# Decaying attention staggered by one group, and a selective scan with eight output buffers

## The diff under test

In the attention the pairs give way to a stagger of one group: each iteration does the first half of group g + 1 and the second half of group g. On TensorE an iteration is projections of g + 1, scores of g, values of g + 1, sums of g. The denominator's sum and the numerator's sums lie in other PSUM banks than before (banks 2 and 3 of the group's four). The reciprocal on VectorE becomes a logarithm and an exponential on ScalarE. In the scan there are eight output buffers instead of four (four of them in space beside the weights), the product of step size and input is made for the next group in the middle of this one, with two buffers, and gating, projection, skip term and sums of the group come later: gating after the scan of state 2, projection at states 3 and 4, skip and first sum at state 7, and from there two sums per state until they have caught up.

```diff
 # attention, TensorE (products, values, scores, sums keep their matmuls)
+            def both(g, j):
+                products(g + 1, 1 - j)
+                scores(g, j)
+                values(g + 1, 1 - j)
+                sums(g, j)
...
+    def summed(j, c, p):
+        bank, at = (3, N) if c and p == 3 else (2, c * N + p * PAIR)
+        return ps(j, bank)[0:P, at:at + PAIR]
...
 # attention, ScalarE: step is exp, exp, ln, exp and the copy of the values
+            def inverse(g, j):
+                act.wait_ge(S["sums"], g + 1)
+                nc.scalar.activation(s[f"den{j}"], ps(j, 3)[0:P, 0:N], ACT.Ln, bias=m.eps[0:P, 1:2]).then_inc(S["den"], 1)
+                act.wait_ge(S["den"], g + 1)
+                nc.scalar.activation(s[f"den{j}"], s[f"den{j}"], ACT.Exp, scale=-1.0).then_inc(S["recip"], 1)
+            def both(g, j):
+                step(g + 1, 1 - j)
+                inverse(g, j)
...
 # attention, VectorE
-                    nc.vector.tensor_scalar(s[f"den{j}"], ps(j, 3)[0:P, 0:N], 1e-6, None, ALU.add)
-                    nc.vector.reciprocal(s[f"den{j}"], s[f"den{j}"]).then_inc(S["recip"], 1)
+            def both(g, j):
+                gates(g + 1, 1 - j)
+                mask(g, j)
+                decays(g + 1, 1 - j)
+                scaled(g + 1, 1 - j)
+                divide(g, j)
...
 # scan
-    C, W, YS, OWN, HALF_S = DI // 128, DI // 128 * N, 4, 2, STATES // 2
+    C, W, YS, OWN, HALF_S = DI // 128, DI // 128 * N, 8, 2, STATES // 2
...
 # scan, TensorE, state q of group i
-                    if q == 1 and not first:
-                        out(i - 1, 0)
...
-                    if q == 0 and not first:
+                    if q == 1 and not first:
                         add(i - 1, STATES - 1)
-                    if q == 1 and not first:
-                        out(i - 1, 1)
-                    if q == 2:
+                    if q in (3, 4) and not first:
+                        out(i - 1, q - 3)
+                    if q == 7:
                         skip(i, first)
                         add(i, 0)
-                    if q == 3:
-                        add(i, 1)
-                    if q == 4:
-                        add(i, 2)
-                    if q >= 4:
+                    if 8 <= q < 14:
+                        add(i, 2 * q - 15)
+                        add(i, 2 * q - 14)
+                    if q >= 14:
                         add(i, q - 1)
...
 # scan, ScalarE: the move out from before the exponentials of states 4, 5 to behind those of 5, 6
-                    if q in (4, 5) and not first:
-                        move(i - 1, q - 4)
...
+                    if q in (5, 6) and not first:
+                        move(i - 1, q - 5)
...
 # scan, GpSimd
-                nc.gpsimd.tensor_tensor(s["dtx"], dt[:, :, span(i, N)], xc[:, :, span(i, N)],
-                                        ALU.mult).then_inc(S["dtx"], 1)
-                pool.wait_ge(S["dtx"], i + 1)
...
-                    if q == 8 and not first:
+                    if q == 8 and not final:
+                        inputs(i + 1, 1 - parity)
+                    if q == 12 and not first:
                         add(i - 1)
...
 # scan, VectorE
-                    if q == 1 and not first:
+                    if q == 2 and not first:
                         gated(i - 1)
```

More of the change, by code:

```diff
@@ L541, in decay_attention_block, with staggered @@
     r4 = lambda a, k: a.rearrange("p (a b) -> p a b", a=k)
+    def summed(j, c, p):
+        bank, at = (3, N) if c and p == 3 else (2, c * N + p * PAIR)
+        return ps(j, bank)[0:P, at:at + PAIR]
+    def staggered(engine, first, both, last):
+        first(0, 0)
+        with engine.Fori(0, GROUPS // 2 - 1) as i:
+            both(2 * i, 0)
+            both(2 * i + 1, 1)
+        both(GROUPS - 2, 0)
+        last(GROUPS - 1, 1)
     with nc.Block() as block:
@@ L558, in _ @@
             pe.wait_ge(m.loaded, m.due)
[L559 to L568, removed]
-                    for p in range(4):
[L570 to L594, removed]
@@ new lines, in products, with values @@
+            def products(g, j):
+                for q, wt in enumerate((w["Wqk"], w["Wff"])):
+                    for c in range(2):
+                        last = nc.tensor.matmul(ps(j, q)[:, 0:N], wt[:, c, :], x[:, c, span(g, N)],
+                                                start=c == 0, stop=c == 1)
+                last.then_inc(S["products"], 1)
+            def values(g, j):
+                pe.wait_ge(S["copied"], g + 1)
+                pe.wait_ge(S["out"], g + 1)
+                for p in range(4):
+                    for c in range(2):
+                        last = nc.tensor.matmul(ps(j, 2 + p // 2)[0:PAIR, (p % 2) * D:(p % 2) * D + D],
+                                                s[f"x{j}"][:, c, p * PAIR:p * PAIR + PAIR], w["Wv"][:, c, :],
+                                                start=c == 0, stop=c == 1)
+                last.then_inc(S["values"], 1)
@@ new lines, in scores, with sums @@
+            def scores(g, j):
+                pe.wait_ge(S["qk"], g + 1)
+                for p in range(4):
+                    last = nc.tensor.matmul(ps(j, 0)[0:PAIR, p * PAIR:p * PAIR + PAIR],
+                                            s[f"k{j}"][:, p * PAIR:p * PAIR + PAIR],
+                                            s[f"q{j}"][:, p * PAIR:p * PAIR + PAIR], start=True, stop=True)
+                last.then_inc(S["scores"], 1)
+            def sums(g, j):
+                pe.wait_ge(S["masked"], g + 1)
+                pe.wait_ge(S["v_copied"], g + 1)
+                nc.tensor.matmul(ps(j, 3)[0:P, 0:N], m.ones[0:PAIR, 0:P],
+                                 s[f"score{j}"].rearrange("p a b -> p (a b)"), start=True, stop=True)
+                for c in range(2):
+                    for p in range(4):
+                        last = nc.tensor.matmul(summed(j, c, p), s[f"v{j}"][:, p, c * P:c * P + P],
+                                                s[f"score{j}"][:, p, :], start=True, stop=True)
+                last.then_inc(S["sums"], 1)
@@ L596, in _, with first, last @@
+            def first(g, j):
+                products(g, j)
+                values(g, j)
+            def both(g, j):
[3 more added lines that the diff above has]
+                sums(g, j)
+            def last(g, j):
+                scores(g, j)
+                sums(g, j)
+            staggered(pe, first, both, last)
         @block.scalar
@@ L599, in _ @@
             act.wait_ge(S["negb"], 1)
[L600 to L623, removed]
@@ new lines, in step @@
+            def step(g, j):
+                act.wait_ge(S["products"], g + 1)
+                nc.scalar.activation(s[f"forget{j}"], ps(j, 1)[:, 0:N], ACT.Exp, bias=s["negb"],
+                                     scale=-1.0).then_inc(S["e"], 1)
+                act.wait_ge(S["min"], g + 1)
+                nc.scalar.activation(s[f"neg{j}"], s[f"neg{j}"], ACT.Exp).then_inc(S["exp"], 1)
+                act.wait_ge(S["u"], g + 1)
+                nc.scalar.activation(s[f"forget{j}"], s[f"forget{j}"], ACT.Ln).then_inc(S["log"], 1)
+                act.wait_ge(S["clip"], g + 1)
+                nc.scalar.activation(s[f"cum{j}"], s[f"cum{j}"], ACT.Exp, scale=w["sign"]).then_inc(S["decay"], 1)
+                act.wait_ge(S["values"], g + 3)
+                for q in range(2):
+                    last = nc.scalar.activation(s[f"v{j}"][:, 2 * q:2 * q + 2, :],
+                                                r4(ps(j, 2 + q)[0:PAIR, 0:2 * D], 2), ACT.Copy)
+                last.then_inc(S["v_copied"], 1)
@@ new lines, in inverse @@
+            def inverse(g, j):
[6 more added lines that the diff above has]
+                inverse(g, j)
+            staggered(act, step, both, inverse)
@@ L629, in _ @@
             nc.vector.tensor_scalar(s["negb"], w["bf"], -1.0, None, ALU.mult).then_inc(S["negb"], 1)
[L630 to L672, removed]
-                    nc.vector.reciprocal(s[f"den{j}"], s[f"den{j}"]).then_inc(S["recip"], 1)
[L674 to L677, removed]
-                    last.then_inc(S["out"], 1)
@@ new lines, in gates @@
+            def gates(g, j):
+                dve.wait_ge(S["products"], g + 1)
+                nc.vector.tensor_scalar(s[f"neg{j}"], ps(j, 0)[:, 0:N], 0.0, None, ALU.min).then_inc(S["min"], 1)
+                dve.wait_ge(S["e"], g + 1)
+                nc.vector.tensor_scalar(s[f"forget{j}"], s[f"forget{j}"], 1.0, 1e6, ALU.add, ALU.min
+                                        ).then_inc(S["u"], 1)
+                dve.wait_ge(S["exp"], g + 1)
+                nc.vector.scalar_tensor_tensor(out=s[f"elu{j}"], in0=ps(j, 0)[:, 0:N], scalar=0.0,
+                                               in1=s[f"neg{j}"], op0=ALU.max, op1=ALU.add).then_inc(S["elu"], 1)
@@ new lines, in decays, with scaled @@
+            def decays(g, j):
+                dve.wait_ge(S["log"], g + 1)
```

(69 more changed lines are left out.)

## The program it belongs to

```python
q = (jax.nn.elu(x @ Wq) + 1.0) * scale
k = jax.nn.elu(x @ Wk) + 1.0
v = x @ Wv
forget = jax.nn.sigmoid(x @ Wf + bf)
log_f = jnp.log(jnp.clip(forget, 1e-06, None))
log_f_cum = jnp.clip(jnp.cumsum(log_f, axis=1), -20.0, 20.0)
exp_neg = jnp.exp(-log_f_cum)
exp_pos = jnp.exp(log_f_cum)
kv = k[..., :, None] * v[..., None, :]
cum_kv = jnp.cumsum(exp_neg[..., None] * kv, axis=1)
Mstate = exp_pos[..., None] * cum_kv
z = exp_pos * jnp.cumsum(exp_neg * k, axis=1)
numerator = jnp.einsum('blm,blmd->bld', q, Mstate)
denominator = jnp.einsum('blm,blm->bl', q, z)[..., None] + 1e-06
h = numerator / denominator
```

```python
A_bar = jnp.exp(dt_e * A)
Bu = dt_e * B_coef[:, :, None, :] * xc[..., None]
def step(hst, inp):
    Ab, bu, c = inp
    hst = Ab * hst + bu
    return (hst, jnp.einsum('bds,bs->bd', hst, c))
_, ys = jax.lax.scan(step, h0, (A_bar, Bu, C_coef))   # over the tokens of an image
y = y + xc * D_skip
y = y * jax.nn.silu(z)
x = residual + y @ w_out
```

## Where the time went without the edit

| what | value |
|---|---|
| time, median of 3 runs | 2731.86 us (2727.55 to 2739.22) |
| the profiled execution | 2728.09 us, span 2726.3 us |
| busy in the span: PE, DVE, ACT, POOL | 2216.0, 1295.8, 1074.7, 944.8 us |
| attention, 84.2 to 190.8 us: PE, DVE, ACT busy | 85.73, 54.23, 22.15 us |
| scan, 1377 to 1779 us: PE, DVE, ACT, POOL busy | 286.14, 365.84, 239.70, 330.28 us |

### One profiled run, no edit

One profiled execution on the slowest core, in us unless ns is written; L12 is line 12 of the kernel. 1 busy time (PEld: TensorE's weight loads), 2 busy tenths in 40 slices (PEclk: granted clock), 3 DMA queues, 4 the chain that ended last, 5 costly groups with the idle time before them and its releaser, 6 DMA issues. The chain is left out here.

```text
span 2726.3 us, 39098 instructions
## 1 busy us (share of the span) xinstructions
PE 2216.0 (81%) x10708; PEld 1468.3 (54%) x10708; DVE 1295.8 (48%) x2165; ACT 1074.7 (39%) x2327; POOL 944.8 (35%) x826
## 2 busy tenths in 40 slices
PE   7886897979998789897857777762999969993995
PEld 5663554434554557444423333341878747883884
DVE  2555612047886223216679999941111126773111
ACT  0325314256665222425666666541323224220332
POOL 0000301005662100000068888823434331554665
PEclk9778858978999889998879999965999979996997
DMA  4001201010000310100000000002555541001675
GB/s 139 19 16 34 63 1 58 13 49 1 0 0 1 96 51 0 36 4 10 5 1 0 0 0 0 0 26 68 177 159 170 149 110 45 9 10 37 173 180 139
DMA packets 88723, 139.66 MB, mean 51 GB/s; under 512 B 32749, under 2 KB 67431, under 8 KB 85324
## 3 DMA queue, kind: packets, MB, share of 16 engines
q1 hardware_dynamic: 67688, 121.05, 13.7%
q0 software_dynamic: 20960, 17.72, 4.2%
HBM read 113.07 MB, written 23.89 MB: 50 GB/s over the span
## 5 line engine op out<-in xcount | busy, mean ns | idle before, releaser
L3373 DVE TENSOR_TENSOR scratch<-scratch,psum 128x512 f32<-128x512 f32 (+1 forms) x116 | 73.9, 637 | 483.3 <-ACT scratch L3351 483.3
L2369 POOL TENSOR_TENSOR scratch<-scratch 128x864 f32<-128x864 f32 x128 | 257.5, 2014 | 30.8 <-DVE scratch L2423 27.9
L2423 DVE TENSOR_TENSOR_SCAN scratch<-psum,scratch 128x864 f32<-128x864 f32 x128 | 250.4, 1956 | 22.0 <-POOL scratch L2349 5.1
L1481 POOL TENSOR_TENSOR scratch<-full,scratch 128x576 f32<-128x576 f32 x96 | 134.8, 1405 | 267.2 <-ACT scratch L1437 244.0
L2322 ACT ACTIVATE psum<-full,rates 128x280 f32 (+1 forms) x384 | 170.4, 486 | 113.9 <-DVE scratch L2423 113.9
L3299 PE MATMUL psum<-scratch,full 128*128 128x256 f32 (+1 forms) x928 | 212.3, 372 | 0.0
L2248 PE MATMUL psum<-scratch,identity 128*128 128x512 f32 (+1 forms) x512 | 208.5, 532 | 0.0
L3299 PEld LDWEIGHTS psum<-scratch,full 128*128 128x128 f32 (+1 forms) x928 | 162.0, 188 | 39.2 <-issue 27.6
L3218 POOL DMA_INDIRECT scratch<-rows,scratch x108 | 103.6, 959 | 212.0 <-PE psum L3281 185.3
L3351 ACT ACTIVATE scratch<-psum 128x512 f32<-128x512 f32 (+1 forms) x116 | 64.6, 557 | 245.8 <-PE psum L3303 245.8
L3314 PE MATMUL psum<-full,scratch 128*128 128x192 f32 (+1 forms) x928 | 154.6, 326 | 0.0
(11 more groups left out here) (492 smaller groups left out, 4317.6 us busy)
## 6 DMA issues: line engine op xcount, KB each, us to landing
full<-a_w SPq DMA_DIRECT2D x24, 1152.0 KB, 5.0
full<-f_Wgu SPq DMA_DIRECT2D x22, 696.0 KB, 5.4
full<-a_w SPq DMA_DIRECT2D x24, 576.0 KB
full<-f_W SPq DMA_DIRECT2D x16, 576.0 KB, 4.0
full<-f_Wdown SPq DMA_DIRECT2D x22, 348.0 KB
sums<-zeros SPq DMA_DIRECT2D x24, 288.0 KB
scratch<-patches SPq DMA_DIRECT2D x8, 864.0 KB, 4.6
full<-sums SPq DMA_DIRECT2D x24, 288.0 KB, 5.9
```

The source lines that it names most:

```text
L1481: nc.gpsimd.tensor_tensor(s[f"b{p % 2}"], delta[:, part(p):part(p) + 1, span(i, N)].broadcast_to([128, 2, N]), s[f"bc{p % AHEAD}"], ALU.mu ...
L2369: nc.gpsimd.tensor_tensor(s[f"b{q % 2}"], s["dtx"], s[f"bc{q % 2}"].broadcast_to([128, C, N]), ALU.mult).then_inc(S["b"], 1)
L2423: nc.vector.tensor_tensor_scan(flat(s[f"h{q % 2}"]), a[q % 2], flat(s[f"b{q % 2}"]), 0.0, ALU.mult, ALU.add).then_inc(S["scan"], 1)
```

## Expected

TensorE was taken to bound the attention and VectorE the selective scan. Gains of 21 us in the attention and 10 us in the scan made 31 us off 2731.86, about 2701 us, range 2687 to 2717.

## Timing with the edit

Change in run time: +0.92%.

The changed kernel takes 2756.21 us (median of 5 runs, 2754.93 to 2765.05) against 2732.76 us before (5 runs): the ratio is 1.0092, 95% interval 1.0068 to 1.0117. It is slower by about 25 us, where 31 us less had been forecast. The profiled execution took 2765.05 us, the slowest of the five and 9 us over their median, so lengths read from its trace can be that much long in all.

A forecast was written before the change was run, and what follows sets the result against it.

The forecast's parts named there:

- VectorE should not meet: Selective scan: TensorE's sums become bunched two per state, but with eight buffers VectorE should not wait for them; no cost counted.
- the sign: Whole kernel: faster by over 0.5% was given 0.87, within 0.5% 0.10, slower 0.03.
- Idle time of some 10 us: Selective scan: a third of VectorE's 32 us idle time goes, from waits at group boundaries, some 10 us.
- 21 us from the attention: Decaying attention: 25 us from the stop and the clock, less about 4 us for filling and draining the pipeline.
- TensorE's stop of 4.26 us per pair of groups: Decaying attention: TensorE's wait before the score matmuls for vector products, 4.26 us per pair, expected to go.
- the mis-sized term: Decaying attention: eight projection matmuls after the stop take 4.20 us instead of 2.10; a high clock saves 2.10 per pair.
- The strongest way to the other side: Attention: in-order VectorE stops TensorE 4.26 us every group, 17 us more, no scan gain, 2749 us; slower given 0.03.

## Afterwards

### Why the prediction was wrong

**The main cause.** The kernel became slower because the scan's gating, projection, skip term and sums were put off within the group. With that deferral alone undone, and all else of the change kept, the kernel took 2696.61 us (ratio to before 0.9876) instead of 2756.21 us (1.0092), and the scan, from its first to its last matmul, 400.5 us instead of 466.5 us (397.8 us before the change). Nothing else of the change costs anything that can be seen: with the whole scan as before and only the new attention, it was 2693.25 us (0.9869).

**How the deferral costs it.** VectorE limits the scan, and its own work did not change; its idle time in the scan rose from 32.0 to 96.6 us. There are three parts; experiments took away most of the first and the second, and the third is an estimate.

1. The clock, the largest. Before, TensorE had about 1.9 us of work or more in every 3 us, and the granted clock was 1.00 through the group. With the sums put off, the states at the end and the head of a group left it 0.4 to 0.8 us of work in some stretches of 2.9 us, the clock fell to 0.50 (1.2 GHz), and the work that came next ran at half speed: the last sum in 3.13 us instead of 1.71, half of a projection in 3.09 us instead of 1.70. When products of a zero matrix filled two of these states, and repeated small matmuls two more, the projection took 1.68 us, the scan fell by 40 us to 426.1 us and the kernel to 2722.56 us, with a fifth more matmuls in the scan (1156 for 960).
2. The order on ScalarE. The projection had been issued at state 1 and its halves moved out at states 4 and 5; now the halves are projected at states 3 and 4 and moved out at 5 and 6, and ScalarE's copy of the coefficients C, which a product on VectorE and GpSimd needs, stands behind the move of the projected output. ScalarE waited 4.25 us in the move, and VectorE 3.44 us for the copy. With the copy put ahead of the move and nothing else, the scan fell by 23 us to 443.5 us, but the granted clock rose with it from 0.76 to 0.80; put ahead in the kernel with the filled states, it took the scan from 426.1 to 418.0 us. So with the clock held the order is worth some 8 us, and about 15 us are shared with the clock: the two edits took off 40 and 23 us alone and 48.5 together.
3. Two sums per state. With two sums and the two spreads TensorE needs 3.15 us for a state at full clock (1560.53 - 1557.38 in the trace after), where VectorE had needed 5.69 us for two, 2.85 us each (1561.52 - 1555.83 in the trace before). Six such states are 1.8 us per group, some 14 us in eight groups. That is an estimate from these rows; it would be most of the 20 us that stay between 418.0 us and the 397.8 us of before. With the states filled and the copy ahead, VectorE still took 6.30 us for two of these states, but no run took this part away by itself.

**Point by point.**

- "VectorE should not meet" TensorE's bunched sums, as there are eight buffers: this step failed, and with it the sign. The sums put off were taken to cost nothing; they and the late projection cost 66 us of the scan (466.5 against 400.5 us). The buffers were never what was waited for: no wait of VectorE's products ended with a sum. VectorE met the late work in three other ways, by its idle time in the scan: its gating waited for the last sum (13.9 us for 3.7 before), its products for ScalarE's copy of C, which came behind the projection or the bunched sums (47.7 us for 6.3), and its scans for GpSimd's products, which need the same copy (18.3 us for 5.1). The prediction had used the granted clock to explain the attention and did not ask what the same change of rhythm would do to the clock in the scan, where it was 0.98 and all of the order on TensorE was about to change.
- Idle time of some 10 us would go from the scan: wrong, none went. With the deferral undone the scan was 400.5 us against 397.8 us before, though the step-size product was still made a group ahead. The product takes GpSimd 2.0 us wherever it stands; the 0.67 us that VectorE waited behind it at the head of a group became 0.67 us in the middle.
- 21 us from the attention: right in mechanism, too small by half. The attention fell by 39.85 us. TensorE's stop of 4.26 us per pair of groups went and the clock rose from 0.69 to 0.94, as forecast; the mis-sized term is the clock's, which had been counted for the eight projection matmuls alone (2.10 us per pair) and came to 25.26 - 14.46 - 4.26 = 6.54 us per pair. The sums gained from it too: sixteen of their matmuls took 2.73 us before and 1.50 us after. A pair took 136.06 - 110.80 = 25.26 us before, and two groups take 14.46 us after.
- The gain of the attention does not arrive in full: it ended 39.8 us earlier and the scan began 30.7 us earlier, with no edit between. With the attention changed alone the kernel gained about 36 us. The stages between run the same instructions, and some took 2 to 3 us longer (a later attention stage 154.6 us for 151.9, the stage just ahead of the scan 47.0 for 43.9). It is no fixed cost: with the states filled and the copy ahead the same stretch took 1191.2 us instead of 1204.7, though these edits lie behind it. What sets it stays open.
- The strongest way to the other side had been placed in the attention, with VectorE stopping TensorE in every group. Nothing of that happened: TensorE stood idle for 63.20 - 61.48 = 1.7 us of the whole attention; the loss came from the half of the change that had been taken as a small gain.

### What to carry to other kernels

An engine that is not the bottleneck is not free to have its work bunched: TensorE was busy 72% of the scan (287.84 of 397.81 us), and the same work spread unevenly cost 69 us. 40 us of that came back when light stretches were filled, so that the clock was high for the heavy ones; 8 us more came back when an in-order engine no longer waited for the late work ahead of something urgent; and a full stretch of 3.15 us a state was slower than the bottleneck's 2.85 us. Before work is put off, the busy time of the off-path engine is to be counted state by state in the new order, at the slower clock too, and it is to be asked which in-order engine will stand in a wait for it with something urgent behind. A wait that is moved to another place in a loop is not gained by that alone: here 0.67 us stayed 0.67 us.

### What the runs showed of the hardware

TensorE with more work was faster: with 1156 matmuls in the scan instead of 960 the scan took 426.1 us instead of 466.5. In a group of the scan with 0.43 us of matmuls in 2.90 us, and 1.04 us in the next 2.91 us, the granted clock went from 1.00 to 0.55 to 0.50, and it came back to 1.00 over 20 us later, when the skip term and the sums filled it; with about 1.9 us of work or more in each 3 us it had stayed at 1.00. The Trainium skill, in "TensorE: Matmul & The Clock Gate", section "Loop structure matters more than you think", says that the loop nest decides whether the matmuls stay warm; this trace agrees, with a loop without any DMA wait in it (clock 0.98 before, 0.76 after, DMA share 0.00 in both).

Repeating small matmuls was not enough to hold the clock: six-fold spreading in four states brought the mean from 0.76 to 0.84, and the projection behind them stayed at 3.09 us. One product of the size of a sum in each of the two states ahead of the projection brought it back to 1.68 us.
